# 22 gathers of the second block ahead of GpSimd's first sums, and the first half's tower in and behind the last two slots

**Profile.** The page is one execution under the profiler, slowest core; times in us unless marked ns, Lnnn a source line. Parts: engine busy times, 40 slices in busy tenths (PEclk is TensorE's granted clock), DMA queues, the critical chain, the costliest instruction groups (busy, mean ns, idle before and its releaser), DMA issues.

```text
span 1761.3 us, 27261 instructions
## 1 busy us (share of the span) xinstructions
PE 1690.2 (96%) x6808; PEld 1278.6 (73%) x6808; DVE 1551.7 (88%) x5159; ACT 1270.4 (72%) x4315; POOL 1393.8 (79%) x1044
## 2 busy tenths in 40 slices
PE   0699999999999999999999999999999999999998
PEld 0376777777777777777777777777777777777773
DVE  0688999999999999999999999999999999999981
ACT  1477777777777777777777777777777777777772
POOL 7399988888888888888888888888888867766770
PEclk9999999999999999999999999999999999999999
DMA  4422221221222222122122212212221221222000
GB/s 112 160 64 64 82 62 61 81 78 46 81 81 62 61 81 80 44 81 81 60 63 81 78 46 81 81 58 65 82 78 45 81 79 54 64 79 75 2 1 1
DMA packets 84369, 119.47 MB, mean 68 GB/s; under 512 B 13201, under 2 KB 34321, under 8 KB 84082
## 3 DMA queue, kind: packets, MB, share of 16 engines
q1 hardware_dynamic: 75586, 112.73, 19.9%
q0 software_dynamic: 8192, 4.21, 1.7%
q10 hardware_dynamic: 432, 0.79, 0.1%
HBM read 109.29 MB, written 8.39 MB: 67 GB/s over the span
## 4 chain that ended last, share of the span: by engine, by line
PE 88%; POOL 8%; issue 2%; DVE 1%; DMA 1%; ACT 0%; ACTq 0%; POOLq 0%; SPq 0%; DVEq 0%
PE ps L516 25%; PE ps L515 25%; PE ps L514 25%; PE ps L504 12%; POOL emb L223 3%; POOL scaled L230 2%; POOL scaled L233 1%; PE ps L508 1%; PE ps L578 1%; POOL fold L238 1%; DVE acc L440 1%; PE ps L572 0%; PE ps L573 0%; DMA x_rep<-x_by_field 0%; ACT scaled L303 0%
## 5 line engine op out<-in xcount | busy, mean ns | idle before, releaser
L303 ACT ACTIVATE scaled<-ps,emb 128x128 f32<-128x128 f32 x4096 | 1171.0, 372 | 393.4 <-PE ps L516 388.1
L440 DVE SCALAR_TENSOR_TENSOR acc<-ps,emb,acc 128x128 f32<-128x128 f32 x3328 | 964.0, 343 | 57.1 <-PE ps L516 42.8
L514 PE MATMUL ps<-w_lo,p_hi 128*128 128x512 f32 x2048 | 904.4, 442 | 7.0 <-DVE acc L440 3.5
L516 PE MATMUL ps<-w_hi,p_lo 128*128 128x512 f32 x2048 | 804.7, 393 | 0.0
L515 PE MATMUL ps<-w_hi,p_hi 128*128 128x512 f32 x2048 | 803.0, 392 | 0.0
L230 POOL TENSOR_TENSOR scaled<-scaled 128x1024 f32<-128x1024 f32 x256 | 614.0, 2399 | 234.0 <-ACT scaled L303 232.8
L514 PEld LDWEIGHTS ps<-w_lo,p_hi 128*128 128x128 f32 x2048 | 385.7, 188 | 152.3 <-issue 61.8
L515 PEld LDWEIGHTS ps<-w_hi,p_hi 128*128 128x128 f32 x2048 | 385.1, 188 | 134.3 <-issue 59.7
L516 PEld LDWEIGHTS ps<-w_hi,p_lo 128*128 128x128 f32 x2048 | 384.6, 188 | 83.5
L233 POOL TENSOR_TENSOR scaled<-scaled 128x512 f32<-128x512 f32 x256 | 333.2, 1302 | 20.1
L504 PE MATMUL ps<-z,w_in 128*128 128x512 f32 x512 | 263.0, 597 | 58.3 <-DVE z L401 58.3
(11 more groups left out here) (42 smaller groups left out, 284.4 us busy)
## 6 DMA issues: line engine op xcount, KB each, us to landing
x_rep<-x_by_field SPq DMA_DIRECT2D x381, 256.0 KB, 3.8
x_by_field<-x_t SPq DMA_DIRECT2D x128, 64.0 KB
emb<-table,ids_sb POOLq DMA_INDIRECT x256, 2.4
scaled<-filt SPq DMA_DIRECT2D x1, 2048.0 KB, 12.1
t_w<-w_top SPq DMA_DIRECT2D x2, 512.0 KB
x_rep<-x_by_field ACTq DMA_DIRECT2D x3, 256.0 KB, 4.8
w_in<-filt SPq DMA_DIRECT2D x1, 384.0 KB, 3.5
w_in<-filt_t SPq DMA_DIRECT2D x1, 384.0 KB, 3.7
```

The lines of the kernel that those rows point to most:

```text
L303: one = nc.scalar.activation(scaled[:, g % 3, H_BANK * c + j, :], ps[:, A_AT + n % A_RING, j * N2:(j + 1) * N2], ACT.Copy, scale=field_sca ...
L440: nc.vector.scalar_tensor_tensor(to, ps[:, D_AT + n % D_RING, j * N2:(j + 1) * N2], field_scalar(g, H_BANK * (A_BANKS + c) + j), before, A ...
L514: nc.tensor.matmul(to, p_hi[:, t % 2, cols], w1_lo[:, c, :], start=True, stop=False)
L516: return nc.tensor.matmul(to, p_lo[:, t % 2, cols], w1_hi[:, c, :], start=False, stop=True)
```

**Timings so far.**

| what | us |
|---|---|
| median of 3 runs | 1762.6 (1761.63 to 1763.06) |
| the profiled execution, its own time | 1763.09 |
| its span in the trace | 1761.3 |
| TensorE matmul busy | 1690.2 (96%) |
| VectorE busy | 1551.7 (88%) |
| GpSimd busy | 1393.8 (79%) |
| ScalarE busy | 1270.4 (72%) |

**Task.**

```python
e = jnp.stack([tbl_0[ids[:, 0]], ..., tbl_31[ids[:, 31]]], axis=1)     # 1024 x 32 x 32
x0 = prev = e
for W in (filter_0, filter_1):                                         # 32*32 -> 128, 32*128 -> 128
    z = jnp.einsum('bhd,bmd->bhmd', x0, prev)
    z = z.reshape(b, h * m, d)
    prev = jax.nn.relu(jnp.einsum('bpd,pn->bnd', z, W[0]))
    outs.append(prev)
z = jnp.sum(jnp.concatenate(outs, axis=1), axis=-1)                    # 1024 x 256
h = jnp.concatenate([z, dense_ctx], axis=1)                            # 1024 x 272
h = jnp.maximum(h @ W_top1 + b_top1, 0.0)                              # 512
h = jnp.maximum(h @ W_top2 + b_top2, 0.0)                              # 256
y = h @ W_top3
```

**Patch.** On GpSimd, the gathers of fields 0 to 21 of block 1 are issued straight behind those of block 0, ahead of the first sum; the other ten are issued one in each of the slots 0 to 9. On TensorE, the first tower layer of the first half of the batch (`t1(0, o)`, four groups `o`) is issued behind the products of the last two slots (groups 0 and 1) and behind the last slot (groups 2 and 3), in three banks used in turn; it waits only for the sums of blocks 0 to 3. Then follow the turn of the last block's sums, the second layer of the first half, the first and second layers of the second half, and the last layer of both. ScalarE's activations follow the same order.

```diff
+EARLY = 22
+TOP1_BANKS = (A_AT, A_AT + 1, R_BANK)
+TOP2_BANKS = (D_AT, D_AT + 1)
+Y_BANKS = (D_AT + 2, A_AT)
...
             for f in range(FIELDS):
                 gather(0, f)
+            for f in range(EARLY):
+                gather(1, f)
             for g in range(SLOTS):
                 fold_products(g)
                 if g < BLOCK_SLOTS // 2:
-                    for f in (2 * g, 2 * g + 1):
-                        gather(1, f)
+                    if EARLY + g < FIELDS:
+                        gather(1, EARLY + g)
...
+            act.wait_ge(small_in, 16 * 5)
+            for o in range(4):
+                relu_t1(0, o)
             take_sum2(BLOCKS - 1)
...
+            relu_t2(0)
+            for o in range(4):
+                relu_t1(1, o)
+            relu_t2(1)
...
+            def t1(half, o):
+                c, n = slice(half * COLS, (half + 1) * COLS), slice(o * P, (o + 1) * P)
+                if o == 0:
+                    pe.wait_ge(sum1_folded, BLOCKS * (half + 1))
+                    pe.wait_ge(s2_taken, BLOCKS // 2 * (half + 1))
+                if half == 0 and o == 0:
+                    pe.wait_ge(small_in, 16 * 5)
+                    pe.wait_ge(ctx_lo, 2)
+                    pe.wait_ge(a_taken, A_BANKS * SLOTS)
+                elif o >= len(TOP1_BANKS):
+                    pe.wait_ge(t_act, 6 * half + o - len(TOP1_BANKS) + 1)
+                to = ps[:, TOP1_BANKS[o % len(TOP1_BANKS)], :]
+                nc.tensor.matmul(to, wc_lhh[:, n], ctx_hhl[:, half, :], start=True, stop=False)
+                nc.tensor.matmul(to, t1_w[:, 0, n], sums[:, 0, c], start=False, stop=False)
+                nc.tensor.matmul(to, t1_w[:, 1, n], sums[:, 1, c], start=False, stop=True).then_inc(t_mm, 1)
...
+                    if g >= SLOTS - A_LEAD and c == 3:
+                        t1(0, g - (SLOTS - A_LEAD))
+            t1(0, 2)
+            t1(0, 3)
             turn_sum2(BLOCKS - 1)
...
+            def t2(half):
+                pe.wait_ge(t_act, 4 if half == 0 else 10)
...
+            def t3(half):
+                if half:
+                    pe.wait_ge(t_act, 12)
...
+            pe.wait_ge(merged, SLOTS)
+            t2(0)
+            for o in range(4):
+                t1(1, o)
+            t2(1)
+            t3(0)
+            t3(1)
```

More of the change, by code:

```diff
@@ L338, in _, with relu_t1, relu_t2 @@
                         place_r(t + 3)
-            take_sum2(BLOCKS - 1)
[L341 to L351, removed]
+            def relu_t1(half, o):
+                act.wait_ge(t_mm, 6 * half + o + 1)
+                nc.scalar.activation(hidden[half][:, o * COLS:(o + 1) * COLS], ps[:, TOP1_BANKS[o % len(TOP1_BANKS)], :],
+                                     ACT.Relu, bias=bias1[:, o:o + 1]).then_inc(t_act, 1)
+            def relu_t2(half):
+                for o in range(2):
+                    act.wait_ge(t_mm, 6 * half + 4 + o + 1)
+                    nc.scalar.activation(hidden2[half][:, o, :], ps[:, TOP2_BANKS[o], :],
+                                         ACT.Relu, bias=bias2[:, o:o + 1]).then_inc(t_act, 1)
+            act.wait_ge(small_in, 16 * 5)
+            for o in range(4):
+                relu_t1(0, o)
+            take_sum2(BLOCKS - 1)
+            relu_t2(0)
+            for o in range(4):
+                relu_t1(1, o)
+            relu_t2(1)
             for half in range(2):
                 act.wait_ge(t_mm, 12 + half + 1)
-                nc.scalar.activation(y[0:1, half * COLS:(half + 1) * COLS], ps[0:1, 4 + half, :],
+                nc.scalar.activation(y[0:1, half * COLS:(half + 1) * COLS], ps[0:1, Y_BANKS[half], :],
                                      ACT.Copy).then_inc(t_act, 1)
@@ L559, in _ @@
                         l1(t + 2, L1_AT[step])
+                    if g >= SLOTS - A_LEAD and c == 3:
+                        t1(0, g - (SLOTS - A_LEAD))
+            t1(0, 2)
+            t1(0, 3)
             turn_sum2(BLOCKS - 1)
[L562 to L575, removed]
+            def t2(half):
+                pe.wait_ge(t_act, 4 if half == 0 else 10)
                 for o in range(2):
                     for k in range(4):
-                        last = nc.tensor.matmul(ps[:, 2 * half + o, :], t2_w[:, k, o * P:(o + 1) * P],
+                        last = nc.tensor.matmul(ps[:, TOP2_BANKS[o], :], t2_w[:, k, o * P:(o + 1) * P],
                                                 hidden[half][:, k * COLS:(k + 1) * COLS], start=(k == 0), stop=(k == 3))
                     last.then_inc(t_mm, 1)
-            for half in range(2):
-                pe.wait_ge(t_act, 8 + 2 * (half + 1))
+            def t3(half):
+                if half:
+                    pe.wait_ge(t_act, 12)
                 for k in range(2):
-                    last = nc.tensor.matmul(ps[0:1, 4 + half, :], w3[:, k:k + 1], hidden2[half][:, k, :],
+                    last = nc.tensor.matmul(ps[0:1, Y_BANKS[half], :], w3[:, k:k + 1], hidden2[half][:, k, :],
                                             start=(k == 0), stop=(k == 1))
                 last.then_inc(t_mm, 1)
+            pe.wait_ge(merged, SLOTS)
[5 more added lines that the diff above has]
+            t3(1)
 def kernel(**inputs):
```

**Effect.** Change in run time: -0.66%.

| what | before | after |
|---|---|---|
| median, us | 1762.66 (1761.63 to 1763.06) | 1750.73 (1750.04 to 1751.68) |
| span of the profiled execution, us | 1761.3 | 1749.9 |
| GpSimd on the chain that ended last | 8% | 2% |

The change makes the kernel 11.9 us faster: a ratio of 0.9934 (95% interval 0.9916 to 0.9951). The forecast was 1746.3, with a range of 1743.5 to 1751.5.

A forecast was written before the change was run, and what follows sets the result against it. The prediction took GpSimd to pace the first sixteen slots and TensorE the later tiles. From 1762.6 it took 9.3 us for the start and 7 for the tail, giving 1746.3 us, range 1743.5 to 1751.5.

The forecast's parts named there:

- 9.3 and 7: Gains in us forecast for the start (slots 0 to 15) and for the tail (the tower), taken off 1762.6.
- That GpSimd paced the first sixteen slots, and TensorE would pace them afterwards: Start: GpSimd takes 7.06 us a slot; one gather less makes about 5.8, below TensorE's 6.42, so TensorE should pace.
- That the start would gain 16 x 0.64 = 10.3 us, less 1: Slots 0 to 15: 0.64 us saved in each, 10.3 us, minus 1 us, leaving 9.3 expected.
- The 1 us that the forecast took off: Start: 1 us deducted from 10.3 because the gathers now travel beside the first field loads.
- That the 22 gathers end near 70.2 us, inside GpSimd's wait: Block 0's last gather starts at 41.47; 22 more, 1.25 us apart, end before the first sum at 71.43.
- The rival, gathers that go only as fast as they land: Start: at 2.35 us each, 22 gathers delay the first sum by 23 us; 1768 us; chance of slower 0.02.
- That the tower's first layer of the first half leaves the end: Tail: its groups fill TensorE's wait for VectorE's last sums and keep its clock up; about 7 us gained.
- took 10.2 us off and gave 3.3 back: Tail: 7.8 us for half a batch's first layer and 2.4 for slow clock, less waits of 2.5 and 0.8.
- the forecast had 2.5: Tail: the last first-layer group was estimated to end 2.5 us after VectorE's last sums.
- 0.8 us ahead of the second half's second layer as forecast: Tail: the second half's second layer newly waits 0.8 us for ScalarE.
- That the old tower began at the lower clock because TensorE had been idle: Tail: first matmuls at half speed, 1.71 us for two parts against 0.86; the slow clock costs some 2.4 us.

**Why the prediction was right in direction and 4.4 us too low.**

The kernel became 11.9 us faster by two causes that add up: the gathers' new place alone gave 6.3 us (1756.32 against 1762.6), because TensorE and no longer GpSimd paces the first sixteen slots; the tower's new place alone gave 5.7 (1756.92), because half of its first layer left the end and the slow clock with it. The forecast had 9.3 and 7, together 16.3. The time, 1750.73, lies in the range, 0.8 us below its upper end: both terms were too large.

**That GpSimd paced the first sixteen slots, and TensorE would pace them afterwards: right.** VectorE takes 102.7 us from slot 0 to slot 16 after the change, 16 x 6.42. With all 32 gathers of block 1 left out on top of it, block 1 reading block 0's rows, those 102.7 us stay as they are and the time falls by a mere 0.5 us, to 1750.22.

**That the start would gain 16 x 0.64 = 10.3 us, less 1: the term that was mis-sized.** The excess was read from GpSimd's own rows, 7.06 us a slot against 6.42 (the product is 10.2; the slip changes nothing). The forecast took it for the kernel's loss, and two parts of it never were. First, GpSimd was early when its slow slots began: its sum of slot 0 was done at 76.3, and VectorE came to that slot only at 78.94, held by TensorE. The excess first used up these 2.6 us; VectorE's first three slots take 18.41 us before and after. On VectorE, the engine that waits for the sums, the sixteen slots shrank from 110.5 to 102.7 us, by 7.8. Second, the kernel before won back 1.5 us right behind slot 16, its lag on the changed kernel falling from 6.7 us at slot 16 to 5.2 in the steady tiles; with the gathers moved alone the lag falls from 8.1 to 6.6, by 1.5 as well. 7.8 - 1.5 = 6.3, and 6.3 is what the gathers alone gave in the times, whose runs spread over 2.5 us. The 1 us that the forecast took off, for gathers that travel beside the first loads, stays open: slot 0 begins 1.1 us later in the changed kernel's profiled run; with the gathers moved alone it begins 0.5 later, and slot 1 already 0.3 earlier than before (85.29 against 85.55).

**That the 22 gathers end near 70.2 us, inside GpSimd's wait: wrong by 5 us, and harmless by luck.** One of them took 4.52 us instead of 0.94, which is 3.6 of the 5; 1.25 is a misread row: the forecast took the gather at 41.47 for the last of block 0, which started at 42.72. So the last ended at 75.2, behind the end of the old wait at 71.43. The sum of slot 0 was done at 79.82, and VectorE reached the slot at 80.03. The lead that shrank the gain, and that the forecast did not know of, also paid for this. The rival, gathers that go only as fast as they land, did not come: they stand 1.25 us apart but for that one.

**That the tower's first layer of the first half leaves the end: right; both sides of the sum were too small.** The forecast took 10.2 us off and gave 3.3 back. Off went 18.4 us of first layer but the 7.8 of the second half, 10.6, and the 1.0 us of turning and copying the last block's sums, which the forecast had left in. Back came 3.8 us from VectorE's last sum to the second layer (1717.46 to 1721.24; the forecast had 2.5, without the turn and ScalarE's activation behind the last group), 0.8 us ahead of the second half's second layer as forecast, 0.5 us of VectorE's last two slots, which the new groups hold up, and 0.3 in the second layer's two pieces. 11.6 - 5.4 leaves 6.2 in the traces, and 5.7 in the times. The two errors went opposite ways, so that the 7 is nearer than its parts.

**That the old tower began at the lower clock because TensorE had been idle: shown.** With three groups of matmuls of the same kind put into the idle time of the old kernel, whose results nobody uses, the first layer took 15.7 us and not 18.4. In the old kernel the granted clock was 0.66 over the 10 us from 1720 on, in which 3.05 us of idle time end and the tower begins; parts took 1.71 us for two and later 0.86, that is 1.2 and then 2.4 GHz. Where TensorE was kept at work, by the added groups or by the change, it was 1.00 in the same stretch. The page "TensorE: Matmul & The Clock Gate" of the Trainium skill says, in its section "What's actually happening", that "the default state is throttled, and activity releases the throttle"; these traces agree.

**What to carry to other kernels.**

When an engine runs slower than the pace for some stretch, read the loss from the engine that waits for it, between the first and the last slot of the stretch: what the slow engine was ahead at the beginning, and what the others win back afterwards, comes off its own excess. Here 10.3 us on the slow engine were 7.8 on the next and 6.3 in the time; 2.6 us of lead and 1.5 won back make the difference, to a tenth. At the end of a kernel, independent work put into the wait for the last sum paid twice here, by the work that left the end (7.8 us) and by the clock that was not lost (2.7 us); count the wait that moves to the end of that work, too.

**What the runs showed of the hardware that was not expected.**

A gather's issue on GpSimd took 4.52 us instead of 0.94 (48.13 to 52.65) while VectorE ran one subtraction of 128 x 4096 elements with both inputs in SBUF. VectorE's row in the changed kernel:

```profile
47.45 4.37 DVE L395 TENSOR_TENSOR w_lo<-scaled,w_hi 128x4096 fp32r<-128x4096 f32 x1
```

It is the only one of the 22 that is long, and it ends 0.8 us behind that subtraction. With the gathers moved alone it came again: the one gather that started inside the subtraction (46.51 to 50.89) took 4.42 us, from 47.30, and ended 0.8 us behind it. The gather before the long one had started ahead of the subtraction (46.88) and kept its 0.94. That the two are cause and effect was not tried by itself. The page "SBUF — State Buffer" of the Trainium skill says, in its section "Who interferes with whom", that a VectorE instruction with two SBUF inputs contends with a GpSimd instruction that reads SBUF. This trace agrees as far as it goes: the gather reads its indices there. The same section takes it that such a subtraction leaves the writing of descriptors alone, and calls that inferred; whether the reading of the indices or the writing was held up, these traces do not show, but an indirect gather was not left alone.
